# Modulation and norm of a slot layer: tokens on partitions with spread rows, in place of transposes and small products

## The diff under test

For the slots, scale and shift of every batch are transposed once in the last attention window, written to DRAM and read back spread over all partitions into two old buffers (scr, shr); gamma_x is spread likewise (gxr). VectorE now makes the modulated tokens with two scalar_tensor_tensor instructions for each tile, at the end of the window before. ScalarE squares them, VectorE sums the squares and multiplies by the reciprocal norm and gamma. The first transpose, the column sums and the product by the diagonal are gone from TensorE, and the modulation from ScalarE. In a window VectorE now writes xn ahead of its copy of proc.

```diff
+        T["shr"], T["scr"] = T["wo_b"], T["wln_b"]
+        T["gxr"] = sb("gxr", [P, D])
+        mod_rows = nc.dram_tensor("mod_rows", (2 * B, D), F32, kind="Internal").ap()
...
+                            act.wait_ge(loads["rows"], 16)
+                            nc.scalar.activation(T["g_rows"][0:2 * B, :], ring[0][0:2 * B, 1, D:2 * D], ACT.Copy).then_inc(later["mod_rows"], 1)
...
+                        nc.tensor.transpose(ring[0][0:2 * B, 1, D:2 * D], T["mod"][:, L1F, 0:2, :].rearrange("p a b -> p (a b)"),
+                                            T["ident"][:, :])
...
+            sp.dma_start(mod_rows, T["g_rows"][0:2 * B, :]).then_inc(loads["rows"], 16)
             linear.sync(sp)
+            sp.dma_start(T["gxr"][:, :], A["L1_ffn_gamma_x"].rearrange("(a d) -> a d", a=1).to_broadcast([P, D])).then_inc(loads["gates0"], 16)
+            sp.wait_ge(loads["rows"], 32)
+            sp.wait_ge(linear.s["wa"], 1)
+            for j, (name, i) in enumerate((("shr", 1), ("scr", 2))):
+                rows = mod_rows[B * j:B * (j + 1), :].rearrange("(a b) d -> a b d", a=1)
+                sp.dma_start(T[name][:, :, :], rows.to_broadcast([P, B, D])).then_inc(loads[f"gates{i}"], 16)
...
-                L.slots.vector_stats(dve)
+                L.slots.vector_stats(dve, 0)
             else:
                 dve.wait_ge(s["ht_ps"], STEPS)
-                L.slots.vector_apply(dve)
-                L.slots.vector_next_stats(dve)
+                L.slots.vector_modulated(dve, 0)
+                L.slots.vector_stats(dve, 1)
             vector_scaled(dve, q)
...
+            if q + 1 == STEPS:
+                L.slots.vector_sums(dve, 0)
             vector_query_sums(dve, q - 1)
             vector_shifted(dve, q)
-        L.slots.vector_sums(dve, 0)
...
-        L.slots.vector_next_apply(dve)
+        L.slots.vector_modulated(dve, 1)
...
-                L.slots.scalar_tokens(act, 0)
+                L.slots.scalar_squares(act, 0)
...
             if q + 1 < STEPS:
                 tensor_transposed(pe, q + 1)
-            else:
-                L.slots.tensor_transposed(pe, 0)
-            if q == STEPS - 1:
-                L.slots.tensor_squares(pe, 0)
             tensor_states(pe, q)
-        L.slots.tensor_gamma(pe, 0)
         L.slots.tensor_tokens(pe, 0)
...
+    def vector_modulated(dve, b):
+
+        if isinstance(b, int) and b == 0:
+            for i in range(3):
+                dve.wait_ge(loads[f"gates{i}"], 32)
+            dve.wait_ge(s["z_rstd"], 1)
+        else:
+            dve.wait_ge(s["n_rstd"], b)
+            dve.wait_ge(s["hsq"], b)
+        for t, x in enumerate(tiles(b)):
+            nc.vector.scalar_tensor_tensor(h0[:, t, :], x, N["mv"][:, t, 0:1], row("scr", b), ALU.subtract, ALU.mult).then_inc(s["h1"], 1)
+        dve.wait_ge(s["h1"], TB * (b + 1))
+        for t in range(TB):
+            nc.vector.scalar_tensor_tensor(ht[:, t, :], h0[:, t, :], N["rstd"][:, t:t + 1], row("shr", b), ALU.mult, ALU.add).then_inc(s["ht"], 1)
 
     def vector_sums(dve, b):
-        dve.wait_ge(s["ss"], b + 1)
-        nc.vector.tensor_copy(ssum[:, :], ma[:, 256:256 + TB]).then_inc(s["ssum"], 1)
+        dve.wait_ge(s["hsq"], b + 1)
+        nc.vector.tensor_reduce(ssum[:, :], hsq[:, :, :], AX.X, ALU.add).then_inc(s["ssum"], 1)
...
     def vector_tokens(dve, b, par=0):
         dve.wait_ge(s["rn"], b + 1)
-        dve.wait_ge(s["xt_ps"], b + 1)
-        nc.vector.tensor_tensor(xns[par][:, :, 0:D], ma[:, 0:S].rearrange("p (t d) -> p t d", t=TB),
-                                rnorm[:, :].unsqueeze(2).to_broadcast([P, TB, D]), ALU.mult).then_inc(s["xn"], 1)
+        for t in range(TB):
+            nc.vector.scalar_tensor_tensor(xns[par][:, t, 0:D], ht[:, t, :], rnorm[:, t:t + 1], T["gxr"][:, :],
+                                           ALU.mult, ALU.mult).then_inc(s["xn"], 1)
...
                 vector_norms(dve, b)
+                vector_tokens(dve, b, par)
             if tail:
                 dve.wait_ge(s["pr_ps"], b - 1)
                 nc.vector.tensor_copy(proc[:, :, 0:D], mb[:, :].rearrange("p (c d) -> p c d", c=SC)).then_inc(s["proc"], 1)
-            if fresh:
-                vector_tokens(dve, b, par)
...
             if nxt:
-                norm_vector_apply(nc, dve, s, "n", tiles(b + 1), N, b + 1)
+                vector_modulated(dve, b + 1)
...
-    def scalar_tokens(act, b):
...
+    def scalar_squares(act, b):
+        act.wait_ge(s["ht"], TB * (b + 1))
+        need(act, s["ssum"], b)
+        nc.scalar.activation(hsq[:, :, :], ht[:, :, :], ACT.Square).then_inc(s["hsq"], 1)
...
-            if fresh:
-                tensor_transposed(pe, b)
             if tail:
...
                 last.then_inc(s["pr_ps"], 1)
-            if fresh:
-                tensor_squares(pe, b)
-                tensor_gamma(pe, b)
             if back:
```

More of the change, by code:

```diff
@@ L158, in network @@
             linear = linear_attention(nc, T, gate_rows, banks, own, sems)
-            slot = slots(nc, T, out, banks, own, sems)
+            slot = slots(nc, T, out, loads, banks, own, sems)
             linear.slots, slot.linear = slot, linear
-            experts(nc, T, A, loads, banks, own, sems, linear, slot)
+            experts(nc, T, A, loads, mod_rows, banks, own, sems, linear, slot)
 class Stage:
@@ L230, in attention @@
         LATER = ["hi", "lo", "sq", "ss", "sn", "snm", "sr", "slot_n", "slot_ps", "se_t", "w1_hi", "w1_lo", "se_hi", "se_lo",
-                 "mean0", "mean", "centred", "wo_b", "bvc", "wv_ps", "wvt", "wvl_ps", "wvl"]
+                 "mean0", "mean", "centred", "wo_b", "bvc", "mod_rows", "wv_ps", "wvt", "wvl_ps", "wvl"]
         FIRST = ["c", "x0", "x1", "x", "wmod_a", "wmod", "wqk", "wv", "rows", "const", "ident0", "vinit", "zero0", "qs0", "cs", "whi", "wlo",
@@ L790, in late @@
                         pe.wait_ge(later["wvt"], 2)
+                        pe.wait_ge(later["mod_rows"], 1)
                         nc.tensor.matmul(ring[0][:, 1, 0:D], wvt[:, :], T["wln"][:, :], start=True, stop=True).then_inc(later["wvl_ps"], 1)
@@ L846, in _, with experts @@
                 windows(window)
-def experts(nc, T, A, loads, banks, own, sems, linear, slot):
+def experts(nc, T, A, loads, mod_rows, banks, own, sems, linear, slot):
     def tmp(name, shape, dt=F32):
@@ L918, in _ @@
             sp.dma_start(T["w2"][:, :, :], A["L1_ffn_w2"].rearrange("(j p) d -> p j d", p=P)).then_inc(loads["w2"], 16)
+            sp.dma_start(mod_rows, T["g_rows"][0:2 * B, :]).then_inc(loads["rows"], 16)
             linear.sync(sp)
+            sp.dma_start(T["gxr"][:, :], A["L1_ffn_gamma_x"].rearrange("(a d) -> a d", a=1).to_broadcast([P, D])).then_inc(loads["gates0"], 16)
[5 more added lines that the diff above has]
+            for i in range(3):
+                sp.wait_ge(loads[f"gates{i}"], 32)
             sp.wait_ge(loads["w2"], 16)
@@ L1054, in _ @@
                     linear.vector_weights(dve)
-                if n == 24:
-                    slot.vector_begin(dve)
                 if n == PAIRS:
@@ L1593, in linear_attention, with slots @@
     return L
-def slots(nc, T, out, banks, own, sems):
+def slots(nc, T, out, loads, banks, own, sems):
     def tmp(name, shape, dt=F32):
@@ L1603, in slots @@
     N, h0 = T["norm"], T["norm"]["h0"]
-    ht = tmp("ht", [P, S])
-    hsq = tmp("hsq", [P, S])
-    gdiag = tmp("gdiag", [P, P])
+    ht = tmp("ht", [P, TB, D])
+    hsq = tmp("hsq", [P, TB, D])
     ssum = tmp("ssum", [P, TB])
@@ L1629, in slots @@
     s = sems("s", ["z_" + n for n in NORM_SEMS] + ["n_" + n for n in NORM_SEMS] +
-             ["one", "gdiag", "ht_ps", "ht", "hsq", "ss", "ssum", "norm", "nm", "rn", "xt_ps", "xn", "xnt_ps", "xnt_hi", "xnt_lo",
+             ["one", "h1", "ht", "hsq", "ssum", "norm", "nm", "rn", "xn", "xnt_ps", "xnt_hi", "xnt_lo",
               "la", "lb", "m_tok", "m_slot", "d", "fa", "fb", "disp", "comb", "sl_ps", "rz", "sl", "slt_ps", "slt_hi", "slt_lo",
@@ L1689, in tiles, with vector_stats, row @@
         return [T["x"][:, bass.ds(TB * b + t, 1), :].rearrange("p a d -> p (a d)") for t in range(TB)]
[L1691 to L1707, removed]
+    def vector_stats(dve, b):
+        norm_vector_stats(nc, dve, s, "z" if b == 0 else "n", tiles(b), N, 1)
+    def row(name, b):
+        return T[name][:, at(b), :].rearrange("p a d -> p (a d)")
+    def vector_modulated(dve, b):
+        if isinstance(b, int) and b == 0:
+            for i in range(3):
+                dve.wait_ge(loads[f"gates{i}"], 32)
[8 more added lines that the diff above has]
+            nc.vector.scalar_tensor_tensor(ht[:, t, :], h0[:, t, :], N["rstd"][:, t:t + 1], row("shr", b), ALU.mult, ALU.add).then_inc(s["ht"], 1)
     def vector_sums(dve, b):
-        dve.wait_ge(s["ss"], b + 1)
-        nc.vector.tensor_copy(ssum[:, :], ma[:, 256:256 + TB]).then_inc(s["ssum"], 1)
+        dve.wait_ge(s["hsq"], b + 1)
+        nc.vector.tensor_reduce(ssum[:, :], hsq[:, :, :], AX.X, ALU.add).then_inc(s["ssum"], 1)
```

(16 more changed lines are left out.)

## The computation

```python
h = _layernorm(x, axis=-1) * (1 + cb) + sb        # cb, sb: one row of 128 per batch
x = x + gb * _L1_ffn_ref(h, ...)

def _L1_ffn_ref(x, gamma_x, gamma_slot, slot_embeds, w1, w2):
    xn = rms_norm(x, gamma_x)                     # x / max(|x|, 1e-12) * sqrt(128) * gamma_x
    se = rms_norm(slot_embeds, gamma_slot)
    logits = einsum('bsd,etd->bset', xn, se)      # 512 slots
    dispatch = softmax(logits, axis=1)
    slots = einsum('bsd,bset->betd', xn, dispatch)
    h = gelu(slots @ w1)
    processed = h @ w2
    combine = softmax(logits.reshape(b, s, e * t), axis=-1)
    return einsum('bnd,bsn->bsd', processed.reshape(b, e * t, d), combine)
```

## Baseline

| what | before |
|---|---|
| median of the timed runs | 571.62 us |
| the profiled execution's own time | 572.39 us |
| its span | 570.4 us |
| TensorE busy (share of the span) | 502.5 us (88%) |
| VectorE busy | 392.1 us (69%) |
| ScalarE busy | 311.3 us (55%) |
| GpSimd busy | 167.3 us (29%) |
| mean granted TensorE clock | 0.963 of full speed |

### One profiled run, no edit

How to read it: one execution, slowest core, us unless ns; L and a number is a source line. 1 busy time by engine, 2 the same in 40 slices (tenths; PEclk the granted TensorE clock), 3 DMA queues, 4 the chain that set the end, 5 groups by cost and what they waited for, 6 DMA issues and landing times. The chain is left out here.

```text
span 570.4 us, 8901 instructions
## 1 busy us (share of the span) xinstructions
PE 502.5 (88%) x3044; PEld 396.5 (70%) x3044; DVE 392.1 (69%) x1039; ACT 311.3 (55%) x518; POOL 167.3 (29%) x182
## 2 busy tenths in 40 slices
PE   4597999999896789798999999999868999999984
PEld 4365666666664668577778778878757888888873
DVE  6878688888795865876986866767655654556621
ACT  2686677777774447446456554455315444655440
POOL 5212113222110564453564555633210110110000
PEclk9999899999999789999999999999779999999989
DMA  3532122212400000000000000000000000000020
GB/s 102 155 100 90 38 80 75 98 52 74 139 1 2 19 1 1 1 0 2 0 2 1 0 2 1 1 1 0 2 0 1 1 1 1 0 1 1 1 65 9
DMA packets 14045, 15.98 MB, mean 28 GB/s; under 512 B 2442, under 2 KB 12212, under 8 KB 14004
## 3 DMA queue, kind: packets, MB, share of 16 engines
q1 hardware_dynamic: 13620, 15.14, 8.5%
q10 hardware_dynamic: 384, 0.33, 0.3%
HBM read 8.10 MB, written 1.06 MB: 16 GB/s over the span
## 5 line engine op out<-in xcount | busy, mean ns | idle before, releaser
L928 POOL TENSOR_TENSOR aw_lo<-aw,aw_hi 128x512 fp32r<-128x512 f32 x68 | 88.3, 1305 | 69.5 <-ACT aw_hi L1096 69.4
L497 DVE TENSOR_REDUCE a_mx<-a_ring 128x2 f32<-128x512 f32 x128 | 85.4, 685 | 24.5 <-PE a_ring L706 23.9
L588 ACT ACTIVATE a_pt<-a_st 128x512 f32<-128x512 f32 x128 | 74.1, 596 | 32.4 <-PE a_st L732 30.7
L1011 DVE TENSOR_TENSOR su<-sg,t_c 128x512 f32<-128x512 f32 x68 | 46.6, 685 | 35.9 <-PE t_c L1164 21.8
L706 PE MATMUL a_ring<-a_kblk,a_qs 96*128 96x512 f32 x128 | 63.9, 505 | 5.9 <-DMA a_kblk<-a_qk_lo 2.9
L1091 ACT ACTIVATE sg<-t_b 128x512 f32<-128x512 f32 x68 | 40.4, 594 | 52.1 <-PE t_b L1164 51.9
L732 PE MATMUL a_st<-a_qs,a_kblk 128*128 128x256 f32 x256 | 55.4, 301 | 4.9 <-ACT a_qs L580 2.6
L732 PEld LDWEIGHTS a_st<-a_qs,a_kblk 128*128 128x128 f32 x256 | 47.3, 196 | 17.1 <-ACT a_pt L588 7.7
L1096 ACT ACTIVATE aw_hi<-aw 128x512 fp32r<-128x512 f32 x68 | 42.4, 627 | 26.8 <-DVE aw L1020 26.1
L1020 DVE TENSOR_TENSOR aw<-su,t_a 128x512 f32<-128x512 f32 x64 | 44.0, 689 | 8.6 <-PE t_a L1173 1.7
L706 PEld LDWEIGHTS a_ring<-a_kblk,a_qs 96*128 96x128 f32 x128 | 25.8, 204 | 26.7 <-DVE a_mx L497 15.2
(11 more groups left out here) (298 smaller groups left out, 1161.2 us busy)
## 6 DMA issues: line engine op xcount, KB each, us to landing
a_qs<-a_qk_hi SPq DMA_DIRECT2D x16, 128.0 KB
a_kblk<-a_qk_hi SPq DMA_DIRECT2D x60, 32.0 KB
a_raw<-in_gu_dram SPq DMA_DIRECT2D x2, 576.0 KB, 3.7
a_qs<-a_qk_lo SPq DMA_DIRECT2D x8, 128.0 KB
a_wmod<-in_gu_dram SPq DMA_DIRECT2D x2, 512.0 KB, 3.6
a_kblk<-a_qk_lo SPq DMA_DIRECT2D x30, 32.0 KB
out_dram<-x SPq DMA_DIRECT2D x1, 896.0 KB, 4.6
x<-in_L_attn_q_dram SPq DMA_DIRECT2D x1, 768.0 KB, 4.5
```

What stands on the lines that cost most here:

```text
L497: nc.vector.tensor_reduce(mx[:, qt, g, 2 * ip:2 * ip + 2], ring[k % 2][:, :, :], AX.X, ALU.max).then_inc(s["max"], 1)
L588: nc.scalar.activation(pt[:, g % 2, nt, 2 * ip:2 * ip + 2, :], st[k % 2][:, :, :], ACT.Exp, scale=ATTN_SCALE).then_inc(s["pt"], 1)
L928: nc.gpsimd.tensor_tensor(aw_lo[:, n % HL, :], aw[:, n % AW, :], aw_hi[:, n % HL, :].bitcast(F32), ALU.subtract).then_inc(s["aw_lo"], 1)
L1011: nc.vector.tensor_tensor(su[:, n % SU, :], sg[:, n % 2, :], u_ps[n % 2][:, :], ALU.mult).then_inc(s["su"], 1)
```

## On the chip

New time over old: 0.9876, so faster.

The kernel after took 564.89 us (median of 4 runs, 562.55 to 566.38), beside 571.88 us before (4 runs, 570.94 to 573.88). The ratio is 0.9876, with a 95% interval from 0.9838 to 0.9914: 7.0 us less. The profiled execution of after was the quickest of its four (562.55 us, span 560.8 us), so the two traces stand 9.6 us apart, more than the medians.

The account below looks back on a forecast made before the run. TensorE was taken to set the pace in the slots, busy about 16.5 of a 17.1 us window. Gains of 6 + 2.8 + 0.5 - 0.3 = 9.0 us gave 562.6 us, 8 times in 10 between 558.5 and 567.5.

Parts of the forecast that it names:

- What leaves TensorE's queue counts, unless the norm chain comes too late.: Six three-batch windows: TensorE loses 1.7 us each, the new norm chain takes some back; 1.0 us gained each, 6 us.
- the 1.50 us ahead of the dispatch products: Each window, from 477.64 to 479.14 us: column sums, diagonal product and a wait for VectorE, counted as leaving TensorE.
- Batch 1's window, 3.5 us less 0.7 for the clock: Dispatch products move under the norm chain; logits 3.5 us sooner, less about 0.7 us for longer 1.2 GHz: 2.8 us.
- The end of linear attention, 0.5 us to be gained: Where linear attention ends, the change was counted to save 0.5 us.
- VectorE's longer modulation falls into its idle time: Ahead of the squares, VectorE's longer modulation was to fit into its idle time; no cost was counted.
- The new transpose and copy in attention, 0.3 us: In attention, the added transpose and copy were counted as a loss of 0.3 us.
- Slower by waits that make the clock fall in every window: Six windows: new short waits lower the clock, 5 us lost in each, about 593 us; chance of slower 0.04.

## Review

### Why the prediction was right, and where its steps failed

**The time** was forecast as 562.6 us, between 558.5 and 567.5, and faster. It is 564.89 us, 7.0 us less than before where 9.0 were counted. Range and direction held.

**The main cause** is the serial trip that the old window made ahead of its dispatch products: a ScalarE step, squares on ScalarE, column sums on TensorE, a copy on VectorE, a product by the diagonal on TensorE, each waiting for the end of the one before. The dispatch products needed none of it but stood behind it in TensorE's order. Without it they start 3.58 instead of 5.24 us after the 32 products that open the window, and a window takes 16.07 instead of 17.03 us. With products, ScalarE step and the old serial waits put back in the six windows, and VectorE left new, a window took 17.09 us; with products, ScalarE step and their waits but without that serial order, 16.50 us.
The Trainium skill, PSUM — Partial Sum Buffer, Engine vs sequencer instructions, says that matmuls start and complete in program order. The trace of before agrees: the dispatch products start at 479.14 us, though their exponentials were there at 475.86.

**"What leaves TensorE's queue counts, unless the norm chain comes too late."** The size came out, 0.95 us for each of six windows where 1.0 was counted, and the count did name what sets the new window: VectorE's copy of the 32 products' result (proc), which stands behind the normalised tokens (xn) and is done at 480.1 us by the count. That is 6.4 us behind the point where the 32 products now begin, and 6.43 us in the trace. What the removed parts weigh one by one, it did not say. With the products' TensorE time put back and nothing else, the dispatch products start 0.89 us later, but the window grew by only 0.15 us, as the combine products wait for the norm chain until then; with their waits as well it grew by no more. With the ScalarE step alone it grew by 0.45 us, and with products, waits and step together by 0.43 us; only the restored serial order brought the rest. The prediction put the 1.50 us ahead of the dispatch products down to TensorE's work and a wait for VectorE. The products' own time explains 0.89 of the 1.66 us by which the dispatch products moved; the rest is waiting through three engines.

**Batch 1's window, 3.5 us less 0.7 for the clock.** The traces show 3.59 us here, and the logits start 3.35 us sooner (7.46 instead of 10.81 us after the row that closes the logits of batch 0), but this is partly luck. The step that failed is the clock's part. It was charged to the kernel after, while the 3.5 us were counted from a window that ran at half speed in part: its dispatch products ran for 2.95 us, against 1.95 in a full window. With TensorE's gaps filled by transposes that nobody reads, so that the clock stayed at full, this stretch took 16.53 instead of 18.40 us in the kernel before, and 14.47 instead of 14.81 us in the kernel after. So the change itself is worth 2.06 us here, and about 1.5 us of the 3.59 is what half speed cost the old window more than the new one. A small part of what is missing is VectorE's order: its two steps on the dispatch result (0.35 and 1.13 us) come between xn and the low part of the transposed tokens, which the logits need and which starts about 0.3 us later for it.

**The end of linear attention, 0.5 us to be gained.** It lost 1.22 us. "VectorE's longer modulation falls into its idle time" holds in the windows, but not here: four products of 0.61 us a pair where two stood, ahead of linear attention's own work, bring its scaled values 2.80 instead of 2.30 us after the column sums. With the clock held at full the stretch lost 0.44 us; the other 0.8 us or so are the clock, which stayed at half speed until about 419 us instead of 415. With the clock at full throughout, the change is worth 7.4 us by the traces and 6.7 us by the medians, not 9.0.

**The new transpose and copy in attention, 0.3 us.** No cost can be read: the first TensorE step compared stands at 400.87 us after and 401.19 before, and in the runs of kernels that are alike up to there it stands anywhere from 399.39 to 403.49 us.

**Slower by waits that make the clock fall in every window** did not happen. The two new waits of 0.20 and 0.25 us left the granted clock at 1.00 in all six windows.

**The rest between 9.6 us by the traces and 7.0 by the medians** goes with the scatter of the clock: after's four runs had spans of 560.8, 562.0, 564.6 and 564.1 us at mean granted clocks of 0.965, 0.962, 0.942 and 0.951, and the trace is of the first. In before's trace a half-speed stretch in the last window but one costs 1.19 us that after's has not.
The Trainium skill, TensorE: Matmul & The Clock Gate, Part 1, calls the point where the clock rises run-variable, with the same kernel showing different numbers of slow matmuls. The four mean clocks fit that, but where the clock rose is seen in one trace only.

### What to carry to other kernels

An instruction in an in-order queue that waits for other engines can hold up all that stands behind it; ask what the next independent instruction loses, not how long the waiting one runs. To learn which of time, wait or order matters, put them back one at a time: here the parts did not add, since the longer of two parallel paths counts. And where a stretch has gaps at half clock, compare two kernels with the gaps filled before a difference there is laid to their code.

### What was not expected of the hardware

Filling TensorE's gaps between 404 and 427 us with transposes that nobody reads held the granted clock at 1.00. It shortened the stretch from the last column sums to the first full window from 36.14 to 31.27 us in after and from 38.51 to 32.89 us in before, and the whole kernels by 6 to 8 us: about as much as the change under study. A VectorE scalar_tensor_tensor of 128x128 took 0.35 us from SBUF with a full row operand, as it did from PSUM (0.347 us).
